# Attention and gated feed-forward on eight cores: GpSimd's large loads one after another, token chunks in two transfers

## The diff under test

Every load of a weight half after the first six, and of a token chunk after the first two, waits on GpSimd for the landing of the large load issued before it. A token chunk is loaded in two transfers of 64 rows, the second behind the landing of the first; a weight half stays one transfer. The planner knows the rule (a large load is not ready before its predecessor is done) and its assumed transfer times change: 6.4 instead of 7.6 us for f32 sources, 2.4 instead of 3.4 us for `wscr`, 2.8 instead of 3.3 us for the store of a copy.

```diff
+ROWS = {"cast": 1, "xt": 2, "again": 1}
+BEHIND = {}
+def is_large(key):
+    return key[0] in ("w", "xt", "part")
...
-            at = max(self.free[e], op[7])
+            at = max(self.free[e], op[7], self.done[self.large] if self.large and is_large(op[2]) else 0.0)
...
+        if is_large(key):
+            BEHIND[key] = self.large
+            self.large = key
...
-            add(("w", n), {"POOL": 0.6}, after, prio=1, mb=7.6,
-                then=lambda: add(("scr",) + w, {"SP": 0.55}, [("w", n)], mb=3.3))
+            in_parts(("w", n), "POOL", after, 6.4, lambda: add(("scr",) + w, {"SP": 0.55}, [("w", n)], mb=2.8))
         else:
-            add(("w", n), {"POOL": 0.6}, after + [("scr",) + w], prio=1, mb=3.4)
+            in_parts(("w", n), "POOL", after + [("scr",) + w], 2.4)
+    def in_parts(key, engine, after, mb, then=None):
+        last = parts_in(key) - 1
+        for r in range(last + 1):
+            part = ("part", r) + key if r < last else key
+            us = 0.6 if engine == "POOL" else 0.5
+            add(part, {engine: us}, after, prio=1 if engine == "POOL" else 5.0, mb=mb / (last + 1), then=then if r == last else None)
+            after = [part]
...
-            add(("xt", g), {"POOL": 0.6}, [("mm", XMM[g - 1])] if g > 2 else [("mm", XMM[0])], prio=1, mb=7.6)
+            in_parts(("xt", g), "POOL", [("mm", XMM[g - 1])] if g > 2 else [("mm", XMM[0])], 6.4)
...
+        def one_at_a_time(eng, key, r):
+            prev = BEHIND[key if r is None else ("part", r) + key]
+            if prev is not None:
+                eng.wait_ge(*at[prev])
...
-            def load_weight(n):
+            def load_weight(n, r=None):
+                one_at_a_time(gp, ("w", n), r)
...
-                nc.gpsimd.dma_start(out=wtile(n), in_=src).then_inc(at["w", n][0], 16)
+                c = rows_of(("w", n), r)
+                nc.gpsimd.dma_start(out=wtile(n)[c], in_=src[c]).then_inc(at["w", n][0], 16)
...
-            def load_xt(g):
+            def load_xt(g, r=None):
+                one_at_a_time(gp, ("xt", g), r)
...
-                nc.gpsimd.dma_start(out=xT[g], in_=xt_h[g]).then_inc(at["xt", g][0], 16)
+                c = rows_of(("xt", g), r)
+                nc.gpsimd.dma_start(out=xT[g][c], in_=xt_h[g][c]).then_inc(at["xt", g][0], 16)
```

More of the change, by code:

```diff
@@ L233, with kind_of, parts_in @@
 SWITCH = {("W", "S"): 0.15, ("D", "S"): 0.108, ("S", "W"): 0.10, ("S", "D"): 0.096, ("D", "W"): 0.106, ("W", "D"): 0.15}
+BEHIND = {}
+def is_large(key):
+    return key[0] in ("w", "xt", "part")
+def kind_of(key):
+    if key[0] == "w":
+        return "cast" if USES.index(USES[key[1]]) == key[1] else "again"
+    return key[0]
+def parts_in(key):
+    return ROWS[kind_of(key)]
 class Schedule:
@@ L246, in __init__ @@
         self.dma_free = 0.0
+        self.large = None
     def add(self, key, engines, after, prio=5.0, then=None, mb=0.0):
@@ L261, in best @@
                     continue
-                op[7] = max([0.0] + [self.done[a] for a in op[3]]) + (0.35 if op[2][0] == "w" else 0.0)
-            at = max(self.free[e], op[7])
+                op[7] = max([0.0] + [self.done[a] for a in op[3]]) + (0.35 if op[2][0] in ("w", "part") else 0.0)
+            at = max(self.free[e], op[7], self.done[self.large] if self.large and is_large(op[2]) else 0.0)
             cand = (at, op[0], op[1], op)
@@ L518, in scores_finished @@
             for n in (NW - 2, NW - 1):
-                add(("w", n), {"POOL": 0.6}, [("scores", 2 * i + 1), ("scr",) + USES[n]], mb=3.4)
+                in_parts(("w", n), "POOL", [("scores", 2 * i + 1), ("scr",) + USES[n]], 2.4)
     def attended_finished(i):
@@ L715, in signal_of @@
 def signal_of(engine, key):
+    if key[0] == "part":
+        return signal_of(engine, key[2:])
     what = key[0]
@@ L916, in pair, with rows_of @@
             return divmod(n, NPAIR)
+        def rows_of(key, r):
+            n = parts_in(key)
+            r = n - 1 if r is None else r
+            return slice(128 // n * r, 128 // n * (r + 1))
+        def one_at_a_time(eng, key, r):
+            prev = BEHIND[key if r is None else ("part", r) + key]
+            if prev is not None:
+                eng.wait_ge(*at[prev])
         def tensor_program():
@@ L1323, in gpsimd_program @@
             carried = [0]
-            def load_weight(n):
-                if n < NW - 2:
+            def load_weight(n, r=None):
+                one_at_a_time(gp, ("w", n), r)
+                if r:
+                    gp.wait_ge(*at["part", r - 1, "w", n])
+                elif n < NW - 2:
                     prev = before_in_slot(n)
@@ L1342, in load_first @@
                 nc.gpsimd.dma_start(out=wtile(n)[:, c], in_=w_h[USES[n][0]][USES[n][1], :, c]).then_inc(sem[f"wq{n}_{q}"], 16)
-            def load_xt(g):
-                if g > 1:
-                    gp.wait_ge(*at["mm", XMM[g - 1 if g > 2 else 0]])
-                nc.gpsimd.dma_start(out=xT[g], in_=xt_h[g]).then_inc(at["xt", g][0], 16)
+            def load_xt(g, r=None):
+                one_at_a_time(gp, ("xt", g), r)
+                gp.wait_ge(*at["mm", XMM[g - 1 if g > 2 else 0]])
+                c = rows_of(("xt", g), r)
+                nc.gpsimd.dma_start(out=xT[g][c], in_=xt_h[g][c]).then_inc(at["xt", g][0], 16)
             def power(key, g, us):
@@ L1406, in gpsimd_program @@
                 what = key[0]
-                if what == "xtr":
+                if what == "part":
+                    {"w": load_weight, "xt": load_xt}[key[2]](key[3], key[1])
+                elif what == "xtr":
                     c = slice(1024 * key[1], 1024 * key[1] + 1024)
```

## The program it belongs to

```python
q, k, v = heads(x @ Wq.T), heads(x @ Wk.T), heads(x @ Wv.T)
p = softmax(q @ k.T / 8 + causal_mask)
x1 = layernorm(x + (p @ v) @ Wo.T)
prev = x1 shifted by one token, zeros first
xr = mu_r * x1 + (1 - mu_r) * prev
xk = mu_k * x1 + (1 - mu_k) * prev
y = layernorm(x1 + sigmoid(xr @ Wr.T) * (relu(xk @ Wk2.T) ** 2 @ Wv2.T))
```

## Baseline

| what | before |
|---|---|
| time, median of 3 runs | 1232.67 us (1230.85 to 1251.9) |
| profiled execution: its own time / span of its slowest core | 1232.39 / 1231.1 us |
| spans of the eight cores | 1220.4 to 1231.1 us |
| TensorE (PE) busy | 1176.1 us, 96% |
| VectorE (DVE) / ScalarE (ACT) / GpSimd (POOL) busy | 62% / 58% / 31% |
| GpSimd's DMA queue (software_dynamic) | 18432 packets, 115.35 MB, 31.8% of 16 engines' span |

### One profiled run, no edit

The page is one execution under the profiler, slowest core; times in us unless marked ns, Lnnn a source line. Parts: engine busy times, 40 slices in busy tenths (PEclk is TensorE's granted clock), DMA queues, the critical chain, the costliest instruction groups (busy, mean ns, idle before and its releaser), DMA issues.

```text
span 1231.1 us, 46589 instructions; the slowest of 8 cores (1220.4 to 1231.1 us)
## 1 busy us (share of the span) xinstructions
PE 1176.1 (96%) x19056; PEld 581.2 (47%) x19056; DVE 758.4 (62%) x1088; ACT 718.9 (58%) x983; POOL 384.1 (31%) x472
## 2 busy tenths in 40 slices
PE   7989999999999999999999999999998999989996
PEld 2455544444444443445655555544444444434453
DVE  2012368566795767852658275655768477686887
ACT  2345667666678776863335544667767677667221
POOL 4000316411264111542117411452116402274152
PEclk9999999999999999999999999999999999989998
DMA  9978568956322257043685537462460425722303
GB/s 203 156 238 229 122 168 193 192 177 234 123 101 81 89 187 219 26 142 116 195 259 191 148 110 236 151 186 84 155 211 31 147 88 201 264 79 88 138 2 137
DMA packets 42688, 187.66 MB, mean 152 GB/s; under 512 B 6392, under 2 KB 7024, under 8 KB 27376
## 3 DMA queue, kind: packets, MB, share of 16 engines
q0 software_dynamic: 18432, 115.35, 31.8%
q1 hardware_dynamic: 24048, 69.32, 18.1%
HBM read 173.91 MB, written 31.72 MB: 167 GB/s over the span
## 4 chain that ended last, share of the span: by engine, by line
PE 84%; DMA 6%; issue 4%; DVE 2%; POOL 2%; ACT 1%; SPq 0%; DVEq 0%; POOLq 0%; ACTq 0%
PE DB L927 53%; PE S L999 11%; PE PVb L1051 11%; PE S L927 6%; PE DB L1034 2%; PE DB L983 2%; DMA x<-x 1%; DMA y<-x 1%; DMA ring<-wscr 1%; DMA Vt<-wq 1%; DMA ring<-wk 1%; ACT P L1133 1%; DMA rscr<-rec 1%; DVE xk L1276 0%; POOL QO L1402 0%
## 5 line engine op out<-in xcount | busy, mean ns | idle before, releaser
L1133 ACT ACTIVATE P<-S 128x1024 bf16<-128x1024 f32 (+3 forms) x640 | 538.1, 897 | 138.6 <-PE S L999 137.1
L927 PE MATMUL DB<-xT,ring 128*32 128x512 bf16 (+1 forms) x3304 | 208.6, 380 | 9.2 <-DVE xT L1296 6.5
L999 PE MATMUL S<-QO,Kt 64*128 64x512 bf16 (+3 forms) x1280 | 178.7, 351 | 10.3 <-ACT P L1133 8.7
L1051 PE MATMUL PVb<-P,Vt 128*32 128x512 bf16 (+3 forms) x2560 | 177.9, 355 | 1.0 <-DVE P L1185 0.5
L1402 POOL TENSOR_TENSOR QO<-u_s,rb 128x512 bf16<-128x512 f32 x63 | 86.1, 1368 | 282.5 <-DMA rb<-rscr 279.7
L1336 POOL DMA_DIRECT2D ring<-wscr x88 | 51.2, 582 | 328.5 <-PE DB L927 262.3
L927 PEld LDWEIGHTS DB<-xT,ring 128*32 128x32 bf16 (+1 forms) x3304 | 110.0, 97 | 79.8 <-issue 15.8
L1212 DVE TENSOR_TENSOR psum<-psum,P 128x2048 bf16<-128x2048 bf16 x96 | 124.9, 1301 | 35.1 <-ACT P L1133 33.9
L1185 DVE TENSOR_TENSOR P<-P,tri_s 128x512 bf16<-128x512 bf16 x128 | 64.0, 501 | 96.6 <-ACT P L1133 96.4
L927 PE MATMUL DB<-ring,QO 128*32 128x512 bf16 (+1 forms) x1808 | 112.3, 382 | 4.7 <-DVE x L1235 3.0
L927 PE MATMUL DB<-xk,ring 128*32 128x512 bf16 (+1 forms) x1824 | 111.6, 380 | 4.2 <-DVE xk L1276 1.9
(11 more groups left out here) (149 smaller groups left out, 1401.0 us busy)
## 6 DMA issues: line engine op xcount, KB each, us to landing
ring<-wscr POOLq DMA_DIRECT2D x88, 1024.0 KB, 6.5
rb<-rscr SPq DMA_DIRECT2D x126, 128.0 KB, 4.0
x<-x SPq DMA_DIRECT2D x28, 512.0 KB, 6.9
y<-x SPq DMA_DIRECT2D x28, 512.0 KB, 5.6
wscr<-ring SPq DMA_DIRECT2D x12, 1024.0 KB, 7.1
xT<-xt POOLq DMA_DIRECT2D x6, 1024.0 KB, 11.8
Vt<-wq SPq DMA_DIRECT2D x4, 512.0 KB, 10.3
Vt<-xt SPq DMA_DIRECT2D x4, 512.0 KB, 11.5
```

What stands on the lines that cost most here:

```text
L927: mi = nc.tensor.matmul(out=out[r:r + w], lhsT=lhs[:, r:r + w], rhs=rhs, start=(cch == 0), stop=(cch == NCH - 1))
L999: mi = nc.tensor.matmul(out=S[k % 2][:, 512 * hh:512 * hh + n], lhsT=Kt[r, T * t + 128 * j:T * t + 128 * j + 128], rhs=QO[g % 2][r, SPW * ...
L1051: mi = nc.tensor.matmul(out=PVb[r:r + 32, q0:SPW], lhsT=Vt[:, D * j + 128 * t + r:D * j + 128 * t + r + 32], rhs=P[:, o:o + n], start=j == ...
L1133: nc.scalar.activation(out=P[:, p0:p0 + 1024].rearrange("p (h w) -> p h w", w=512)[:, :, 0:n], in_=S[k % 2][:].rearrange("p (h w) -> p h w ...
```

## Measured

Slower: a run takes 4.3% more time than it did.

The changed kernel took 1288.15 us (median of 4 runs, 1282.96 to 1289.74), the kernel before 1233.36 us beside it. The ratio is 1.0432, with a 95% interval of 1.0403 to 1.046: about 55 us lost between the medians, where 1234 us was forecast.

A forecast was written before the change was run, and what follows sets the result against it. TensorE was taken to bound the kernel (1231.1 us span); up to 2.3 us won at weight waits, 0 to 6 us lost to late loads and a few us either way from reordering gave 1234 us, range 1222 to 1248.

The forecast's parts named there:

- At most 55 us can be had, and only 2.3 us are waits for weight loads: TensorE, busy 1176.1 of 1231.1 us: transfer changes gain at most 55 us; two waits for late weight loads make 2.3 us.
- The second load of the clump comes at about the same moment, the third later: Three weight halves around 561 us: in series they land at 567, 573 and 579; the second landed at 573.8 before.
- The ring of four covers most of that; 0 to 6 us lost: Four weight slots mostly hide the third half's delay; 0 to 6 us lost to late clumps or QO scalings behind loads.
- The sum of all loads: GpSimd's queue: all loads in series take about 680 us of the span, so it fits, with waits where slots free in clumps.
- A few us either way because the planner orders anew: Instruction orders of the whole kernel: the planner orders everything anew, a few us gained or lost.
- The rival that was named: GpSimd, held at landings, delivers scalings and squares late in eight steps, 3 to 4 us each: about 1262 us; slower: chance 0.08.

## Review

### Why the prediction was wrong

**The main cause.** The kernel became 4.3% slower because a large load that is issued only when its predecessor has landed cannot overlap it, and in clumps of loads the weight halves and token chunks reach a TensorE that is 96% busy too late. On the slowest core 31.9 of the 39.9 us by which TensorE was idle longer are waits for them. With the new instruction orders kept and only the waits for landings taken away, the kernel took 1255.5 us, 1.4% over before; with them it lost 4.3%. With the old orders and one load at a time it took 1322 us (6.8% over), with the old orders and two at a time 1235.8 us (ratio 1.0003).

**"At most 55 us can be had, and only 2.3 us are waits for weight loads"**: the bound on the gain held, and there was no gain. But waits of 2.3 us in all say only that the loads were in time as they were issued, not how much room they had.

**"The second load of the clump comes at about the same moment, the third later"**: this held. The clump is three weight halves that the kernel before issued between 560.91 and 567.28 us. The second landed 12.9 us after the first issue in both kernels, the third at 21.6 instead of 15.3 us.

**"The ring of four covers most of that; 0 to 6 us lost"**: this is the step that failed. The prediction stopped its sum after three loads. In the trace before, four more follow within 24 us, one of them a token chunk; in series each handed its delay to the next, and the last landed 56.7 us after the first issue instead of 40.9. TensorE's waits for halves and chunks, all loads counted, rose from 2.6 to 34.5 us on the slowest core; on no core were they over 2.6 us before or under 24.0 us after. Before, two halves issued 1.7 us apart landed at 573.8 and 576.2 us, 2.4 us from each other; in series each costs its whole 5.6 us and the next issue on top. That pair is the closest on its core: over the 68 pairs of halves that the eight cores issued less than 2.5 us apart, the landings are 3.4 us from each other in the median. The sum of all loads, about 680 us of the span, was sound (88 x 5.6 us, 12 x 6.2 and eight of about 10 make 647), but a queue that is about half empty on average is full in a clump.

The Trainium skill, page "DMA: Bandwidth & Descriptors", section "Anatomy of one DMA — SWDGE (gpsimd) path", splits a transfer into about 2.0 us fixed and the bytes at 436 GB/s. By that fit 1 MB is 2.4 us of moving and 4.4 us in all, an estimate. The closest landings, 2.4 us apart, agree with its moving part, and the median of 3.4 us is longer; alone a half took 5.6 us here, more than the estimate. What the chain gave up, by the landings, is 56.7 less 40.9, or 15.8 us, in this clump, 2.6 us for each of the six loads behind the first.

**The clock** was not in the prediction's sum at all. TensorE was busy 14.3 us longer for the same matmuls. After a wait of 6.24 us for a half, 32 matmuls took 3.60 us instead of 1.8 to 1.9: they ran at 1.2 GHz, and the granted clock of that stretch of 100 us was 0.92 instead of 1.00. Such a wait is thus paid a second time. The Trainium skill, page "TensorE: Matmul & The Clock Gate", section "Loop structure matters more than you think", warns that TensorE goes cold with a long DMA wait between every matmul. The trace agrees in kind: those 3.60 us stand behind a single wait.

**"A few us either way because the planner orders anew"**: mis-sized. The new orders, with the split chunks and without the waits, cost 1.4%, about 17 us, most of it in TensorE's waits for exponentials (13.9 us against 8.7), for xk (7.0 against 1.9) and for weight halves (6.9 against 2.3). Which part of the new order does this was not tried. The planner is not all loss: with the waits and whole chunks, its new orders are better (4.6%) than the old ones (6.8%).

**The rival that was named**, GpSimd standing still and its arithmetic late, had the right direction and, for the changed kernel, the wrong main mechanism. With the old orders, loads free to overlap in pairs, and GpSimd held behind each issue for the landing before, the kernel lost 1.9%, and one wait of 13.1 us is the largest part. GpSimd stood at landings for 128 us there, and for 236 us with one load at a time, which lost 6.8%; how much of the 6.8% is standing stays open. In the changed kernel, what of it shows is TensorE waiting 6.6 us for the copies of attention output, against 0.5 us with the same orders and no wait: ahead of the two longest VectorE had stood 5.2 and 5.7 us for GpSimd's arithmetic, which itself came behind a scaling that waited for its reciprocals. The split of the token chunks was not to blame: with whole chunks the ratio was 1.0464, with split ones 1.0432.

### What to carry to other kernels

A small wait for loads on a busy engine shows that prefetch is in time, not that it has slack: before thinning out a queue, follow a whole clump of loads to its end, with the slots they fill, rather than the mean load of the queue. To limit loads in flight, try two before one: here two cost nothing, and one at a time cost 6.8% with the same orders. A wait put beside a load also stops everything else that the issuing engine does behind it: here one stand of 14.1 us on GpSimd became a wait of 13.1 us on TensorE.

### What the runs showed of the hardware

Three 1 MB loads, free to overlap, had landed 15.3 us after the first issue; one at a time they took 21.6 us. With two in flight the whole clump of seven loads landed within 39.9 us, no later than without a limit (40.9). Serving one load at a time made the median load faster by only 0.9 us (6.5 to 5.6). After a wait of 3.05 us TensorE ran at its lower clock, 1.2 GHz, at first: the 64 matmuls behind it took 6.22 us, against 3.45 to 3.66 elsewhere.
